# A four-stage convolution kernel: one pair of inputs and the convolution's bands requested later, one pair's statistics taken a unit later

**Profiler page.** One profiled execution on the slowest core, in us unless ns is written; L12 is line 12 of the kernel. 1 busy time (PEld: TensorE's weight loads), 2 busy tenths in 40 slices (PEclk: granted clock), 3 DMA queues, 4 the chain that ended last, 5 costly groups with the idle time before them and its releaser, 6 DMA issues.

```text
span 179.1 us, 3529 instructions; the slowest of 8 cores (175.9 to 179.1 us)
## 1 busy us (share of the span) xinstructions
PE 169.4 (95%) x1320; PEld 163.7 (91%) x1320; DVE 142.2 (79%) x229; ACT 129.0 (72%) x223; POOL 78.3 (44%) x79
## 2 busy tenths in 40 slices
PE   7899359999999999999999999999999999999994
PEld 7798349999999999999999999878999999999993
DVE  1573647998999999989999999678489985689541
ACT  3388077789969988989988699264079979199630
POOL 3298320699406997049923270010059400298000
PEclk9999987999999999999999999999999999999999
DMA  5899999998661798573456657130007870300011
GB/s 115 216 302 212 315 312 319 315 342 273 246 204 38 179 283 287 154 232 118 133 217 168 211 159 227 74 119 0 0 4 210 248 237 12 109 10 4 0 59 59
DMA packets 10193, 30.09 MB, mean 168 GB/s; under 512 B 1648, under 2 KB 3072, under 8 KB 10176
## 3 DMA queue, kind: packets, MB, share of 16 engines
q1 hardware_dynamic: 10176, 29.86, 54.8%
HBM read 29.27 MB, written 0.52 MB: 166 GB/s over the span
## 4 chain that ended last, share of the span: by engine, by line
PE 67%; DMA 11%; issue 10%; POOL 7%; DVE 1%; SPq 1%; ACT 1%; DVEq 0%; POOLq 0%
PE ACC L979 29%; PE G L951 14%; PE CONV L951 13%; DMA RAWW<-w 11%; PE CONV L994 7%; POOL W1C L409 2%; POOL P L440 2%; PE STAT L979 2%; POOL Xl L399 1%; POOL XN L389 1%; PE CONV L1002 1%; PE WARM L920 1%; PE ACC L899 1%; POOL RS L364 1%; DVE XN L635 1%
## 5 line engine op out<-in xcount | busy, mean ns | idle before, releaser
L364 POOL TENSOR_TENSOR RS<-VE,half 128x1 f32<-128x1 f32 (+1 forms) x8 | 7.2, 901 | 65.5 <-DVE VE L624 65.5
L979 PE MATMUL ACC<-Hl,W2h 128*128 128x256 f32 x184 | 31.1, 288 | 2.9 <-DVE Hl L684 2.9
L680 DVE TENSOR_TENSOR W1l<-RAWW,W1h 128x1024 fp32r<-128x1024 f32 x22 | 30.2, 1377 | 3.0 <-ACT W1h L462 2.6
L979 PE MATMUL ACC<-Hh,W2h 128*128 128x256 f32 x184 | 30.3, 283 | 2.1 <-ACT Hh L509 2.0
L680 DVE TENSOR_TENSOR W2l<-RAWW,W2h 128x1024 fp32r<-128x1024 f32 x23 | 29.4, 1280 | 2.5 <-ACT W2h L462 2.5
L979 PE MATMUL ACC<-Hh,W2l 128*128 128x256 f32 x184 | 30.2, 283 | 0.0
L979 PEld LDWEIGHTS ACC<-Hl,W2h 128*128 128x128 f32 x184 | 25.8, 191 | 3.7 <-DVE Hl L684 3.6
L979 PEld LDWEIGHTS ACC<-Hh,W2h 128*128 128x128 f32 x184 | 25.4, 189 | 2.5 <-issue 2.2
L462 ACT ACTIVATE W1h<-RAWW 128x1024 fp32r<-128x1024 f32 x22 | 23.1, 1057 | 6.1 <-DMA RAWW<-w 6.0
L979 PEld LDWEIGHTS ACC<-Hh,W2l 128*128 128x128 f32 x184 | 25.5, 189 | 0.0
L462 ACT ACTIVATE W2h<-RAWW 128x1024 fp32r<-128x1024 f32 x23 | 24.1, 1056 | 0.9 <-DMA RAWW<-w 0.9
(11 more groups left out here) (99 smaller groups left out, 327.0 us busy)
## 6 DMA issues: line engine op xcount, KB each, us to landing
RAWW<-w SPq DMA_DIRECT2D x46, 512.0 KB, 4.9
XT<-x SPq DMA_DIRECT2D x3, 512.0 KB, 12.6
P<-cw_band SPq DMA_DIRECT2D x3, 512.0 KB, 10.1
RAWW<-w SPq DMA_DIRECT2D x4, 256.0 KB, 6.7
XT<-x SPq DMA_DIRECT2D x2, 256.0 KB, 3.7
XT<-cw_edge SPq DMA_DIRECT2D x1, 288.0 KB, 3.9
out<-XT SPq DMA_DIRECT2D x1, 256.0 KB, 2.1
out<-XT SPq DMA_DIRECT2D x2, 128.0 KB, 1.7
```

Of the source, the lines that this page charges most:

```text
L364: nc.gpsimd.tensor_tensor(RS[:, s], VE[:, s], half[:, s], ALU.pow).then_inc(rs_done, 1)
L680: nc.vector.tensor_tensor(dst, src, high.bitcast(F32), ALU.subtract).then_inc(wlo, 1)
L979: ins = nc.tensor.matmul(product_of(E, m), w[:, par, TPU * j + i, m * PART:(m + 1) * PART], high[:, u % RING, N * i:N * (i + 1)], start=j ...
```

**Starting point.**

| what | value |
|---|---|
| time, median of 3 runs | 180.7 us (179.25 to 195.03) |
| the profiled execution: its time; span of its slowest core | 180.83 us; 179.1 us |
| PE busy, DVE busy, ACT busy, POOL busy | 169.4, 142.2, 129.0, 78.3 us |
| 10 to 20 us: PE busy, granted clock, DMA share, GB/s | 7.63 us, 1.00, 0.95, 249 |
| 20 to 30 us: the same | 7.34 us, 0.83, 0.98, 320 |
| 30 to 40 us: the same | 10.00 us, 1.00, 1.00, 329 |
| 50 to 60 us: the same | 10.00 us, 1.00, 0.40, 113 |

**Computes.**

```python
x = x + mlp(gn(x), L0)           # per channel: gelu(x @ w1 + b1) @ w2 + b2
x = x + conv3x3(gn(x), L1)       # 8 -> 8 channels, binarized weights, edge padding
x = x + mlp(gn(x), L2)           # as L0
x = x + mlp(gn(x), L3)           # as L0, exact gelu

def _gn(v, G=4, eps=1e-05):      # group norm: one mean and one variance for each pair of channels
    g = v.reshape(B_, G, C_ // G, H_, W_)
    m = jnp.mean(g, axis=(2, 3, 4), keepdims=True)
    s = jnp.var(g, axis=(2, 3, 4), keepdims=True)
    return ((g - m) / jnp.sqrt(s + eps)).reshape(v.shape)
```

**Modification.** The third pair of x (`load_pair(2)`) is requested after chunk 0 of pass 2 instead of after chunk 2 of pass 1. The three bands are requested after chunks (3, 0), (3, 2) and (4, 0) instead of (2, 0), (2, 2) and (3, 0); band 0 lands in a tile of its own, the others in the third and fourth quarter of P1. The signs of the bands are taken at units (3, 2) to (5, 3), those of the edge weights at (6, 0) to (6, 2). The sums of the second pair of x stand after unit 3 instead of after units 0 and 1, those of the third pair after units 6 and 7 instead of 4 and 7. The second pair's aggregate, mean, `deviate`, variance and `add_eps` each stand one unit later; those of the other pairs stay.

```diff
--- before.py
+++ after.py
@@ -95,7 +95,8 @@
          (L2[1], 0): [(10, 1)], (L3[0], 0): [(11, 0), (11, 1)], (L3[0], 1): [(11, 2)], (L3[0], 2): [(11, 3)]}
 BAND_DMAS = 3
 
-SIGN_AT = [(2, 0), (2, 1), (2, 2), (3, 1), (4, 1), (4, 3), (5, 1), (6, 0), (6, 2)]
+SIGN_AT = [(3, 2), (3, 3), (4, 0), (4, 1), (5, 1), (5, 3), (6, 0), (6, 1), (6, 2)]
+X_SUMS_AT = {(0, 3): [(1, 0), (1, 1)], (1, 2): [(2, 0)], (1, 3): [(2, 1)], (3, 0): [(3, 0)], (3, 3): [(3, 1)]}
 
 
 def splits(E, j, at):
@@ -174,8 +175,8 @@
 
 
         band_cols, edge_cols = 2 * PAIRS * KS * PART, BLKS * KS * PART
-        pair_cols = BLKS * NP
-        BANDR = P1[:, 1:PAIRS].rearrange("p g b n -> p (g b n)")[:, 0:band_cols]
+        band_home = sb("band_home", [PART, band_cols // BAND_DMAS])
+        BANDR = [band_home] + [P1[:, g].rearrange("p b n -> p (b n)") for g in (2, 3)]
         edge_places = edge_cols // (DC * N)
         EDGER = XT[0:EPART, 0:edge_places].rearrange("p e c n -> p (e c n)")
         piece = 512
@@ -324,17 +325,18 @@
             load_pair(1)
             for dst, src in ((BT2, b2), (BT2P, b2own)):
                 sp.dma_start(dst[:], src).then_inc(bias_in, 16)
-            bands_after = {chunk_no(2, 0): 0, chunk_no(2, 2): 1, chunk_no(3, 0): 2}
+            bands_after = {chunk_no(3, 0): 0, chunk_no(3, 2): 1, chunk_no(4, 0): 2}
+            pairs_after = {chunk_no(2, 0): 2, chunk_no(3, 1): 3}
             edges_after = {chunk_no(2 * g + 5, 1): g for g in range(PAIRS - 1)}
             for q in range(RAW, CHUNKS * PASSES):
                 load_chunk(q)
-                if q in (chunk_no(1, 2), chunk_no(3, 1)):
-                    load_pair(2 if q == chunk_no(1, 2) else 3)
+                if q in pairs_after:
+                    load_pair(pairs_after[q])
                 if q in bands_after:
                     i = bands_after[q]
                     at = slice(band_cols // BAND_DMAS * i, band_cols // BAND_DMAS * (i + 1))
-                    sp.dma_start(BANDR[:, at], cw_band[:, at]).then_inc(band_in[i], 16)
-                if q == chunk_no(2, 3):
+                    sp.dma_start(BANDR[i][:, 0:band_cols // BAND_DMAS], cw_band[:, at]).then_inc(band_in[i], 16)
+                if q == chunk_no(3, 3):
                     for dst, src in ((CWO, cw_own), (CBO, cb_own), (of_row, edge_pairs)):
                         sp.dma_start(dst[:], src).then_inc(own_in, 16)
                 if q == chunk_no(4, 3):
@@ -537,11 +539,14 @@
 
                 if i < len(band_pieces):
                     act.wait_ge(band_in[band_pieces[i] * BAND_DMAS // band_cols], 16)
-                    dst, src, at = BANDF, BANDR, band_pieces[i]
+                    dst, at = BANDF, band_pieces[i]
+                    home, off = divmod(at, band_cols // BAND_DMAS)
+                    raw = BANDR[home][:, off:off + piece]
                 else:
                     act.wait_ge(edge_weights_in, 16)
-                    dst, src, at = EDGEF, EDGER, edge_pieces[i - len(band_pieces)]
-                nc.scalar.activation(dst[:, at:at + piece], src[:, at:at + piece], ACT.Sign).then_inc(signs, 1)
+                    dst, at = EDGEF, edge_pieces[i - len(band_pieces)]
+                    raw = EDGER[:, at:at + piece]
+                nc.scalar.activation(dst[:, at:at + piece], raw, ACT.Sign).then_inc(signs, 1)
 
             def first_chunk_hi(k, i, landed, count):
                 act.wait_ge(landed, 16)
@@ -689,8 +694,8 @@
                 dve.wait_ge(g2_done, unit(E, UPE))
                 dve.wait_ge(biased, biased_by(E))
 
-                if E in L0 and E >= 2:
-                    dve.wait_ge(signs, min(-(-pair_cols * (E // 2) // piece), len(band_pieces)))
+                if E in L0 and E >= 4:
+                    dve.wait_ge(signs, 4 if E < 6 else len(band_pieces))
                 src = ACC[E % 2][:].rearrange("p (c n) -> p c n", c=DC)
                 if E in L3:
                     nc.vector.tensor_tensor(XT[:, 2 + E - L3[0]], src, XT[:, residual(E)], ALU.add).then_inc(evicted, 2)
@@ -862,18 +867,18 @@
                         w_lo(*weights)
                 if E not in L0:
                     continue
-                if E == 0 and j < 2:
-                    sums_of_x(1, j)
-                if E % 2 == 1 and j in (0, 3) and E + 3 in L0:
-                    sums_of_x((E + 3) // 2, j // 3)
-                if E % 2 == 0 and j == 2:
-                    if E >= 2:
-                        sums_of_pair(E // 2 - 1)
-                    aggregate(E // 2 + 1)
-                if E % 2 == 0 and j == 3:
-                    deviate(E // 2 + 1)
-                if E % 2 == 1 and j == 0:
-                    add_eps((E + 1) // 2)
+                for g, e in X_SUMS_AT.get((E, j), []):
+                    sums_of_x(g, e)
+                if E % 2 == 0 and E >= 2 and j == 2:
+                    sums_of_pair(E // 2 - 1)
+                for J in range(1, JOB_OWN):
+                    first = 2 * UPE * (J - 1) + 2 + int(J == 1)
+                    if u == first:
+                        aggregate(J)
+                    if u == first + 1:
+                        deviate(J)
+                    if u == first + 2:
+                        add_eps(J)
                 if u == unit(5, 1):
                     prepare_own()
                 if E % 2 == 1 and E >= 3 and j == 3:
@@ -1017,10 +1022,11 @@
                     g2(0)
                 if u >= BEHIND and u != BEHIND:
                     g2(u - BEHIND)
+                late = int(E == 1)
                 if E % 2 == 1:
-                    if j == 0:
+                    if j == late:
                         mean_over_partitions((E + 1) // 2)
-                    if j == 1:
+                    if j == late + 1:
                         variance_over_partitions((E + 1) // 2)
             for u in range(UPE * C - BEHIND, UPE * C):
                 g2(u)
```

**Predicted.** The supply of weights was taken to bound the kernel where the change acts; -1.5 us for the chunk's landing and +3.0 us for a new stand gave +1.5 us, forecast 182.0 us, from 178.5 to 185.0 us.

**Outcome.** Change in run time: +1.8%.

| | before | after |
|---|---|---|
| time, median (before: with one more run, beside the changed kernel) | 180.85 us | 183.49 us (183.02 to 184.55) |
| profiled execution: time; span of the slowest core; mean span of the 8 cores | 180.83; 179.1; 177.55 us | 183.02; 181.2; 179.79 us |
| ratio of the times | | 1.0184, 95% interval 1.0099 to 1.027 |

The kernel is slower by some 2.6 us (medians), 1.0 to 2.7% by the interval. An execution counts as slow, and is left out of the ratios, the mean spans and the times of the experiments, when the cores of one die take over 1% longer than those of the other at a lower clock or when it takes over 1.5% more than the fastest of its kernel (one of the four before, of 195.03 us).

A forecast was written before the change was run, and what follows sets the result against it.

The forecast's parts named there:

- The chunk of unit 2 lands some 1.5 us sooner: Weight chunk that Hh of unit 2 needs: without the third pair's 512 KB sharing transfers, 1.5 us come off.
- The clock still falls early: TensorE before unit 8: the clock should still fall, one stand of some 4 us taking the place of two.
- the wait for the second pair: Early units: VectorE stands 4.29 us for the second pair of x, so TensorE stands 2.94 us; this wait is removed.
- Unit 8 has no slack: Unit 8 read Xl 0.28 us after its end; VE moves 3.5 us, some 3 us reach TensorE as a stand.
- The new stand may also lower the clock again: TensorE at unit 8: the new stand may lower the clock again, costing up to 2 us.
- the sum of -1.5 + 3.0 us: Up to unit 8: -1.5 us for the chunk's landing plus 3.0 us for the new stand, +1.5 us in all.
- What is lost up to unit 8 is carried to the end: After unit 8: the +1.5 us reaches the end, since TensorE is bound afterwards and later bands and signs leave room.
- The way to a faster end: Up to unit 8: chunk 4 us sooner, clock up, GpSimd's way after VE 4.3 us; about 177.5 us.

**Why the prediction was right, and which of its steps missed.**

The prediction was 182.0 us, 178.5 to 185.0 us, within 2% the likeliest and slower more likely than faster; 183.49 us was measured, 1.84% over the kernel before.

The main cause of the slowdown is the second pair's statistics, a unit later: they delay Xh and Xl, the high and low part of the normalised pair that unit 8 reads, TensorE stands 3.2 us for them on every core, and its clock falls behind the stand. With only these statistics moved the kernel took 185.74 and 186.79 us (3.4% slower than before); with only the requests, the signs and the third pair's sums moved it took 179.00 us (0.5% faster).

- **The chunk of unit 2 lands some 1.5 us sooner, since the third pair no longer shares the transfers.** Near in size: ScalarE took it at 19.46 us against 20.70 us, mean of the cores, 1.24 us sooner. The reason is not shown: with the requests left as they were and only the second pair's statistics moved it was taken at 19.89 us, with only the requests and the third pair's sums moved at 19.61 us, so most of the gain is there either way.
- **The clock still falls early, since one stand of some 4 us takes the place of two.** Missed in the profiled execution: between 14 us and unit 8 no core had a stand over 1.84 us, and the clock was 0.99 to 1.00 between 24 and 34 us on all of them. The estimate took TensorE's idle time from the wait for the second pair to the landing, on the one core that had waited longest; before, six of the eight cores had kept their clock as well. The early fall is not gone, though: in four other profiled executions with the same program up to unit 7 it came on 8 of 32 cores between 19 and 30 us (before: on two of eight), beside single stands of 1.1 to 2.5 us, and in three of the four the slowest core was among them.
- **Unit 8 has no slack, and some 3 us of the delay reach TensorE as a new stand.** Right: 3.23 to 3.25 us for Xh on all eight cores. From VE, the variance with eps added, to the end of Xl it was 5.9 us (5.6 us forecast). The delay of VE came near only by luck: a unit of 2.85 us and the eviction of 1.40 us make 4.25 us, of which 3.5 us were taken without a reason, and measured from the chunk VE moved from 9.0 us on the slowest core before to 11.8 us (about 12.5 us forecast), by 2.8 us. With `add_eps` put ahead of the eviction, VE came 1.43 us sooner, and with a root shorter by 1.03 us the stand shrank to 0.77 us.
- **The new stand may also lower the clock again, by up to 2 us.** This term was named and then left out of the sum of -1.5 + 3.0 us; it is the step that made the forecast low. With 13 idle matmuls filling the stand, units 7 and 8 took 9.49 us instead of 10.92 us at nearly the same start of unit 8, so the clock costs 1.4 us a core. With it the sum is 2.9 instead of 1.5 us, and 182.0 becomes 183.4 us. That the sum fits so well is partly luck: by the means of the cores in the two profiled executions it was 1.45 us gained up to unit 7 and 4.34 us lost in units 7 and 8.
- **What is lost up to unit 8 is carried to the end.** Not in full: between the two profiled executions 2.88 us lost at the start of unit 9 were 2.24 us at the end, as five of the eight cores before, and none after, lost clock once more behind the convolution.
- **The way to a faster end: the chunk 4 us sooner, the clock up, GpSimd's way shorter.** None of the three happened with the change as it is: the chunk came 1.24 us sooner, the clock fell behind the new stand, and GpSimd's way from VE took 5.9 us. With `add_eps` put ahead of the eviction that way took 4.9 us and the clock stayed up in unit 8: 181.78 us, mean span 177.14 us over four executions, against 179.9 us for the change and 176.25 us for the kernel before, so even that is no gain.

The two prices of the root (RS, on GpSimd) are worth a look at what runs beside it. Here is the kernel before on core 7, the only one on which its root took 0.55 us instead of 1.46 to 1.48 us:

```profile
31.07 0.55 POOL L364 TENSOR_TENSOR RS<-VE,half 128x1 f32<-128x1 f32 x1 [8.98 <-DVE VE L624]
...
31.11 1.23 DVE L680 TENSOR_TENSOR W1l<-RAWW,W1h 128x1024 fp32r<-128x1024 f32 x1
```

The root began 0.04 us ahead of the low part of the weight. Where the low part began first, as in the changed kernel on core 0 (32.73 us against 32.78 us), the root took 1.58 us and ended 0.4 us after it. With only the requests and the third pair's sums moved, the root began 0.03 to 0.19 us ahead of the low part on all eight cores and took 0.55 us. The Trainium skill, "SBUF — State Buffer", section "Who interferes with whom", says that a VectorE instruction with two SBUF inputs contends with a GpSimd instruction that reads SBUF, that the port pair they share is an exclusive lock for which the order of issue decides who blocks, and that a VectorE instruction with at most one SBUF input, outside the 2-port modes, does not contend. The traces agree where the low part is first: it reads two tiles of SBUF, while the eviction reads PSUM and one tile of SBUF, and beside the eviction the root took 0.55 us. That the root, when it is first, holds up the low part is not seen here: that took 1.22 to 1.23 us either way.

**What to carry to other kernels.**

Before a statistic is moved back to dodge an early wait, count its whole way to its first reader against the slack there: here the slack was 0.28 us on the slowest core, on six others unit 8 already waited 0.2 to 1.3 us, and a unit of 2.85 us was added. A stand of 3 us on TensorE is to be priced with the clock behind it (1.4 us here), and a single small instruction on a chain of waits belongs ahead of a long one in its engine's program (`add_eps` ahead of the eviction: 181.78 us in place of 183.49 us). Look at all cores before crediting a change with the waits of the slowest: six of eight had kept their clock. And look at more than one execution: the mean span of the profiled one before was 1.3 us over that of 18 others.

**What the runs showed of the hardware that was not expected.**

Behind the convolution, between 120 and 136 us, the granted clock falls to its lower level once on some cores and stays at the full one on others of the same execution: on five of eight cores before, on none after (nor in a second profile of the changed kernel), on three with `add_eps` put ahead of the eviction and on four with 13 idle matmuls in the stand. From the start of g1(9) to the end it is 138.7 to 139.5 us without that fall and 140.2 to 140.8 us with it, some 1.3 us a core. It is not spread evenly over the runs: it came on 1 of 24 cores in the three profiled executions in which the clock also fell in unit 8 on every core, and on 18 of 40 in the five in which it did not. So the changed kernel is spared there a part of what it loses in unit 8: between the two profiled executions 2.88 us lost at g1(9) are only 2.24 us in the mean span, and the idle matmuls and the earlier `add_eps` show less in the time than in unit 8. TensorE runs small matmuls in that stretch on every core (two to four at a time, of 2 and of 128 columns); what decides between the two clocks, and whether the one fall keeps off the other, was not tried and stays open.
